# Rank sums behind the maxima, inputs in six buffers, expert weights loaded in the second layer

## The diff under test

The residual buffer xres and its 32 loads go; the input buffer xin gets six places in turn, and the residual is read from it. A load of xin waits in addition until the job six before it has used its residual. The expert weights are loaded in slots 18 to 25 instead of 4 to 11. The fixed block of padding rows is stored in slot 20 instead of behind the plan. In the second layer VectorE's three steps on ranks go from in front of the second, third and fifth maximum of a slot to behind the third, fourth and sixth, and GpSimd's masking of places follows. TensorE gets filler matmuls (7 behind the last projection, 7 behind the rank, 3 and 7 around the gate of the next slot, 32 behind the last rank). In the expert stage the last tile's statistics come before the inversion of the tile ahead.

```diff
+INPUTS = 6
-        xin = sb("xin", [P, 2, BLK, X1_ROW])
-        xres = sb("xres", [P, 2, BLK, D])
+        xin = sb("xin", [P, INPUTS, BLK, X1_ROW])
...
# SyncE, load_input(i, par, n, d)
                 if k >= 2:
                     hold(sp, x_turned, 2 * i + par + d - 1)
+                if k >= INPUTS:
+                    hold(sp, xb_ready, k - INPUTS + 1)
+                    if layer_of(k - INPUTS) == 1:
+                        hold(sp, row_tails, k - INPUTS - B + 1)
...
-            def load_residual(i, par, n):
-                if n >= 2:
-                    hold(sp, y_ready, 2 * i + par - 1)
-                    if layer_of(n - 2) == 1:
-                        hold(sp, row_tails, 2 * i + par - 1 - B)
-                if layer_of(n) == 0:
-                    src = x[2 * i + par]
-                else:
-                    src = x1_dram[2 * i + par - B][:, 0:D]
-                sp.dma_start(xres[:, par], src.rearrange("(b p) f -> p b f", p=P)).then_inc(xres_in[par], 16)
...
-                if is_job(n):
-                    load_residual(i, par, n)
+                if n == B + 4:
+                    hold(sp, consts_ready, CONST_STEPS)
+                    sp.dma_start(rows_dram[E * REGION:E * REGION + P], pad_rows[:]).then_inc(pads_out, 16)
...
# TensorE
-            def keep_busy(times):
+            def keep_busy(times, bank=ps_exp[0]):
                 for _ in range(times):
-                    nc.tensor.matmul(ps_exp[0][:], ident_b[:], ...)
+                    nc.tensor.matmul(bank[:], ident_b[:], ...)
...
                     if u == LATE_O[n <= B] + 1 and hf == 0 and is_job(n - 1):
                         project(i, par, n)
+                        if n == JOBS:
+                            pe.wait_ge(max_reduced, unit_base(JOBS, 1))
+                            keep_busy(7, ps_max[0])
...
                     if u == 6 and hf == 0 and is_job(n - 2) and layer_of(n - 2) == 1:
                         gate(i, par, n)
                     if u == 0 and hf == 0 and is_job(n - 3) and layer_of(n - 3) == 1:
                         rank(i, par, n)
+                        if n == JOBS + 1:
+                            keep_busy(7, ps_max[0])
+                    if u == 5 and hf == 0 and n == JOBS + 1:
+                        keep_busy(3, ps_max[0])
+                    if u == 6 and hf == 0 and n == JOBS + 1:
+                        keep_busy(7, ps_max[0])
...
             rank((JOBS + 2) // 2, 0, JOBS + 2)
+            keep_busy(32, ps_max[0])
...
# ScalarE
-                    if u == 4 and hf == 0 and 4 <= n < 4 + E:
-                        load_expert(n - 4)
+                    if u == 4 and hf == 0 and B + 2 <= n < B + 2 + E:
+                        load_expert(n - B - 2)
...
# VectorE
                 for u in range(8):
-                    if u in (1, 2, 4) and hf == 0 and is_job(n - 3) and layer_of(n - 3) == 1:
-                        place(i, par, n, u // 2)
                     if is_job(n + 1 + hf) and u < UNITS[layer_of(n + 1 + hf)]:
                         reduce_unit(i, par, n, hf, u)
+                    if u in (2, 3, 5) and hf == 0 and is_job(n - 3) and layer_of(n - 3) == 1:
+                        place(i, par, n, (u - 1) // 2)
...
             def expert_step(i, t):
                 if 0 <= t - 1 < TILES:
                     add_t(i, t - 1)
+                if t == TILES:
+                    statistics_t(i, t - 1)
+                    mean_var_t(i, t - 1)
                 if 0 <= t - 2:
                     invert_t(i, t - 2)
-                if 0 <= t - 1 < TILES:
+                if 0 <= t - 1 < TILES - 1:
                     statistics_t(i, t - 1)
                 if 0 <= t - 2:
                     out_t(i, t - 2)
-                if 0 <= t - 1 < TILES:
+                if 0 <= t - 1 < TILES - 1:
                     mean_var_t(i, t - 1)
...
# GpSimd: add_bias, make_rows and normalise_input read xin[:, job % INPUTS]; in step:
-                    if u == 1 and hf == 0 and is_job(n - 3) and layer_of(n - 3) == 1:
+                    if u == 3 and hf == 0 and is_job(n - 3) and layer_of(n - 3) == 1:
                         mask_places(i, par, n)
...
# SyncE, behind the plan
             pad_regions(sp, range(0, E, 2))
-            sp.dma_start(rows_dram[E * REGION:E * REGION + P], pad_rows[:]).then_inc(pads_out, 16)
             sp.wait_ge(plan_ready, 1)
```

More of the change, by code:

```diff
@@ L241, in seq_postln_kernel @@
         xin_in = [sem(f"xin_in{p}") for p in range(2)]
-        xres_in = [sem(f"xres_in{p}") for p in range(2)]
         parts_out = [sem(f"parts_out{p}") for p in range(2)]
@@ L353, in load_input @@
                     hold(sp, x_turned, 2 * i + par + d - 1)
+                if k >= INPUTS:
+                    hold(sp, xb_ready, k - INPUTS + 1)
+                    if layer_of(k - INPUTS) == 1:
+                        hold(sp, row_tails, k - INPUTS - B + 1)
                 if layer_of(k) == 0:
-                    src, to = x[2 * g + p], xin[:, p, :, 0:D]
+                    src, to = x[2 * g + p], xin[:, k % INPUTS, :, 0:D]
                 else:
                     hold(sp, x1_out[p], 16 * (g - B // 2 + 1))
-                    src, to = x1_dram[2 * g + p - B], xin[:, p]
+                    src, to = x1_dram[2 * g + p - B], xin[:, k % INPUTS]
                 sp.dma_start(to, src.rearrange("(b p) f -> p b f", p=P)).then_inc(xin_in[p], 16)
-            def load_residual(i, par, n):
-                if n >= 2:
-                    hold(sp, y_ready, 2 * i + par - 1)
-                    if layer_of(n - 2) == 1:
-                        hold(sp, row_tails, 2 * i + par - 1 - B)
-                if layer_of(n) == 0:
-                    src = x[2 * i + par]
-                else:
-                    src = x1_dram[2 * i + par - B][:, 0:D]
-                sp.dma_start(xres[:, par], src.rearrange("(b p) f -> p b f", p=P)).then_inc(xres_in[par], 16)
             def store_parts(i, par, n, d):
@@ L635, in turn_x @@
                     pe.wait_ge(xin_in[p], 16 * (i + 3))
-                    src = xin[:, p, :, 0:D]
+                    src = xin[:, k % INPUTS, :, 0:D]
                 else:
@@ L712, in rank @@
                 last.then_inc(ranked, 1)
-            def keep_busy(times):
+            def keep_busy(times, bank=ps_exp[0]):
                 for _ in range(times):
-                    nc.tensor.matmul(ps_exp[0][:], ident_b[:], shifted_b[:, 0:P].unsqueeze(1).to_broadcast([P, 4, P]),
+                    nc.tensor.matmul(bank[:], ident_b[:], shifted_b[:, 0:P].unsqueeze(1).to_broadcast([P, 4, P]),
                                      start=True, stop=True, skip_group_check=True)
@@ L1384, in add_bias @@
             def add_bias(i, par, n):
-                hold(pool, xres_in[par], 16 * (i + 1))
+                hold(pool, xin_in[par], 16 * (i + 1))
                 if n >= 1:
                     hold(pool, y_ready, 2 * i + par)
-                nc.gpsimd.tensor_tensor(xb[:], xres[:, par], bo_all[:, layer_of(n)].unsqueeze(1).to_broadcast([P, BLK, D]),
+                nc.gpsimd.tensor_tensor(xb[:], xin[:, n % INPUTS, :, 0:D], bo_all[:, layer_of(n)].unsqueeze(1).to_broadcast([P, BLK, D]),
                                         ALU.add).then_inc(xb_ready, 1)
@@ L1421, in normalise_input @@
                 for blk in range(BLK):
-                    ins = nc.gpsimd.tensor_scalar(xhat[:, blk], xin[:, p, blk, 0:D], xin[:, p, blk, D + 1:D + 2],
-                                                  xin[:, p, blk, D + 2:D + 3], ALU.mult, ALU.mult)
+                    ins = nc.gpsimd.tensor_scalar(xhat[:, blk], xin[:, (n + 4) % INPUTS, blk, 0:D], xin[:, (n + 4) % INPUTS, blk, D + 1:D + 2],
+                                                  xin[:, (n + 4) % INPUTS, blk, D + 2:D + 3], ALU.mult, ALU.mult)
                 ins.then_inc(xhat_ready, 1)
@@ L1432, in make_rows @@
                     hold(pool, rows_out[p], 32 * (g - B // 2))
-                nc.gpsimd.tensor_tensor(rows[:, p, :, D:2 * D], y[:], xres[:, p], ALU.add)
+                nc.gpsimd.tensor_tensor(rows[:, p, :, D:2 * D], y[:], xin[:, (n - 1) % INPUTS, :, 0:D], ALU.add)
                 nc.gpsimd.tensor_copy(rows[:, p, :, TOKEN_AT].bitcast(I32), token_no[:]).then_inc(row_tails, 1)
```

## The program it belongs to

```python
x = x + attention(x, Wq, Wk, Wv, Wo, bo, causal=True)     # 16 heads of 8
x = layernorm(x)                                          # end of the first layer
hn = layernorm(x) * ln1_g + ln1_b
r = x + attention(hn, wq, wk, wv, wo, bo1)                # second layer, not causal
hn2 = layernorm(r) * ln2_g + ln2_b
idx = argmax(hn2 @ gate_w + gate_b)                       # one of E = 8 experts for each token
mid = relu(hn2 @ w1[idx] + b1[idx])                       # F = 512
out = layernorm(r + mid @ w2[idx] + b2[idx])
```

## Where the time went without the edit

| what | before |
|---|---|
| time, median of 3 runs | 605.05 us |
| the profiled execution's own time | 603.84 us |
| its span in the profile | 601.8 us |
| busy: PE, DVE, ACT, POOL | 537.8, 476.7, 419.4, 407.0 us |
| first layer, 30 to 220 us: PE, DVE busy of 190 us | 185.74, 165.11 us |
| the same: busy share of the DMA engines | 0.79 |
| second layer, 240 to 420 us: PE, DVE busy of 180 us | 166.91, 161.92 us |
| 480 to 504 us: PE busy of 24 us, granted clock | 7.03 us, 0.65 |
| experts, 512 to 590 us: PE busy of 78 us | 75.11 us |
| L1164, first rank sum on DVE, one | 164 ns |
| L717, a filler matmul of 512 columns, median and longest | 389, 634 ns |
| residual loads (xres) in the trace's chain of waits | 4% of the span |

### Its profile

One profiled execution on the slowest core, in us unless ns is written; L12 is line 12 of the kernel. 1 busy time (PEld: TensorE's weight loads), 2 busy tenths in 40 slices (PEclk: granted clock), 3 DMA queues, 4 the chain that ended last, 5 costly groups with the idle time before them and its releaser, 6 DMA issues.

```text
span 601.8 us, 18854 instructions
## 1 busy us (share of the span) xinstructions
PE 537.8 (89%) x6051; PEld 331.1 (55%) x6052; DVE 476.7 (79%) x1352; ACT 419.4 (70%) x974; POOL 407.0 (68%) x899
## 2 busy tenths in 40 slices
PE   6999999999999998889999999999989934999991
PEld 3556666666665654444444444444444424899991
DVE  3777889988888989998898888888888252677772
ACT  2157777777776766678888888888877812887881
POOL 5357878878887987545666666666655651687773
PEclk9999999999999999999999999999999965999997
DMA  4767788898788766555555555556540015233310
GB/s 123 129 125 139 129 137 154 153 181 176 146 161 167 128 126 130 111 101 107 111 117 116 119 118 119 119 120 119 111 83 29 29 44 169 70 88 99 89 56 9
DMA packets 76794, 68.49 MB, mean 114 GB/s; under 512 B 11000, under 2 KB 67871, under 8 KB 76712
## 3 DMA queue, kind: packets, MB, share of 16 engines
q1 hardware_dynamic: 67784, 55.80, 46.6%
q10 hardware_dynamic: 6144, 5.27, 4.5%
q0 software_dynamic: 2784, 6.37, 3.0%
HBM read 44.26 MB, written 22.74 MB: 111 GB/s over the span
## 4 chain that ended last, share of the span: by engine, by line
PE 59%; DVE 13%; DMA 8%; issue 7%; POOL 5%; SPq 3%; ACT 3%; DVEq 0%; POOLq 0%
PE ps_max L533 13%; PE ps_acc L605 12%; DVE negmax L1020 8%; PE ps_max L812 5%; PE ps_x L655 4%; DMA xres<-in_L_attn_x_dram 4%; PE ps_acc L824 4%; PE ps_acc L679 3%; PE ps_mv L626 3%; DVE rest L1033 2%; PE ps_mv L824 2%; PE ps_max L541 2%; PE ps_exp L812 2%; DMA parts_dram<-parts 2%; POOL probs L1357 2%
## 5 line engine op out<-in xcount | busy, mean ns | idle before, releaser
L1020 DVE TENSOR_REDUCE negmax<-ps_max 128x2 f32<-128x512 f32 (+1 forms) x448 | 298.5, 680 | 53.3 <-PE ps_max L541 27.2
L850 ACT ACTIVATE probs<-ps_exp 128x512 f32<-128x512 f32 x448 | 254.3, 594 | 84.6 <-PE ps_exp L572 79.8
L533 PE MATMUL ps_max<-qk_ops 61*128 61x256 bf16 (+1 forms) x1024 | 163.3, 259 | 21.1 <-DVE negmax L1020 14.4
L572 PE MATMUL ps_exp<-qk_ops 64*128 64x256 bf16 (+1 forms) x1024 | 159.3, 260 | 0.9 <-ACT probs L850 0.6
L605 PE MATMUL ps_acc<-probs,v_aug 128*32 128x256 f32 (+1 forms) x2048 | 124.7, 359 | 2.1 <-POOL probs L1357 1.8
L533 PEld LDWEIGHTS ps_max<-qk_ops 61*128 61x128 bf16 x1024 | 60.3, 94 | 101.4 <-issue 46.2
L1357 POOL TENSOR_SCALAR_AFFINE_SELECT probs<-probs 128x256 f32<-128x256 f32 (+1 forms) x192 | 89.6, 482 | 12.3 <-ACT probs L850 10.5
L605 PEld LDWEIGHTS ps_acc<-probs,v_aug 128*32 128x32 f32 x2048 | 52.9, 109 | 49.8 <-issue 16.7
L1382 POOL TENSOR_TENSOR parts<-rest,parts 128x512 bf16<-128x512 f32 x32 | 37.1, 1159 | 40.6 <-ACT parts L898 38.6
L572 PEld LDWEIGHTS ps_exp<-qk_ops 64*128 64x128 bf16 x1024 | 61.2, 94 | 5.5 <-ACT probs L850 4.0
L541 PE MATMUL ps_max<-causal_g,shifted_b 64*128 64x128 bf16 (+1 forms) x384 | 59.3, 233 | 0.0
(11 more groups left out here) (147 smaller groups left out, 935.6 us busy)
## 6 DMA issues: line engine op xcount, KB each, us to landing
parts_dram<-parts SPq DMA_DIRECT2D x32, 384.0 KB, 3.8
qk_ops<-parts_dram SPq DMA_DIRECT2D x64, 192.0 KB
qk_ops<-parts_dram SPq DMA_DIRECT2D x64, 128.0 KB
trow<-rows_dram SPq DMA_DIRECT2D x39, 130.0 KB, 2.1
qk_ops<-parts_dram SPq DMA_DIRECT2D x64, 64.0 KB
x_dram<-yn SPq DMA_DIRECT2D x16, 131.0 KB, 4.5
xin<-x_dram SPq DMA_DIRECT2D x16, 131.0 KB, 2.4
xin<-in_L_attn_x_dram SPq DMA_DIRECT2D x16, 128.0 KB, 2.9
```

The costliest lines, as they stand in the source:

```text
L533: last = nc.tensor.matmul(bank[:, a * nk:(a + 1) * nk], q_ops[at:at + MAX_ROWS, r, h, blk * P:(blk + 1) * P], k_ops[at:at + MAX_ROWS, r, h ...
L572: last = nc.tensor.matmul(bank[:, w * nq:(w + 1) * nq], k_ops[at:end, r, h, kb * P:(kb + 1) * P], q_ops[at:end, r, h, q0:S], start=(w == 0 ...
L850: nc.scalar.activation(probs[:, hf, u], ps_exp[u % 2][:], ACT.Exp, scale=SCALE).then_inc(exp_done, 1)
L1020: nc.vector.tensor_reduce(dst, src, AX.X, ALU.max, negate=True).then_inc(max_reduced, 1)
```

## Measured

The edit saved 0.73% of the run time.

The kernel after takes 599.33 us (median of 12 runs, 598.69 to 602.67) beside 605.04 us before (median of 12 runs): a ratio of 0.9927 with a 95% interval from 0.9906 to 0.9947. The profiled execution took 598.72 us, and its span is 596.6 us.

A forecast was written before the change was run, and what follows sets the result against it. It took TensorE as nearly full in the first layer, VectorE as busy 161.9 of 180 us in the second. Terms -3 - 2 + 0.5 - 1.3 + 1.5 - 0.6 - 0.1 = -5.0 us gave 600.0 us, range 594.0 to 605.5.

The forecast's parts named there:

- the residual load of the first layer: First layer: dropping residual loads and moving expert weights out of its slots returns at most 4.2 us; 3 us taken.
- The rank sums behind a maximum: Second layer, VectorE: rank sums behind a maximum free a score bank earlier, 0.15 us in each of 13 slots, 2 us.
- expert loads in the second layer: Second layer: expert loads issued by ScalarE cost perhaps 0.5 us, set against the gain.
- seven fillers ahead of the gate: Between the last projection and the gate of the slot before: seven fillers delay the last residual addition, costing 1.5 us.
- The clock at the hand-over: Hand-over to the experts: slow clock loses 2.6 us; fillers may keep it up but may run out, so 1.3 us gained.
- one store fewer: Behind the plan: one pad store fewer saves 0.6 us.
- The last tile's statistics: Expert stage: taking the last tile's statistics earlier saves 0.1 us.

## Review

### Why the prediction was right in direction and size

The forecast was 600.0 us, by a sum of 5.0 us; 599.33 us were measured, 5.7 us less than before. That the sum came out so near is in part luck: the second layer returned nothing where 1.5 us had been forecast, and the fillers ahead of the last job's ranks cost at most 0.2 us where 1.5 us had been set against the gain. These two misses cancel. The stretches below are times between the residual additions, one for each of the 32 jobs, in one profiled execution of each kernel; a slot is the time from one addition to the next.

**The main cause is the residual load of the first layer.** Before, GpSimd waited for it up to 1.9 us at a time (9.5 us in all up to 230 us), because it was asked for late, only in the slot that needs it, and took 7.9 us to land. At jobs 1, 3, 5, 7, 9 and 11 GpSimd's addition began 0.07 us behind the landing. GpSimd also masks the exponentials that TensorE needs, so its waits stretched the slots: TensorE's largest wait for masked exponentials up to 230 us was 5.4 us in 12 pieces, and is 0.4 us in 2 after the change (in total, times, longest; before, then after):

```profile
PEld ps_acc L605 <- POOL probs L1357: 5.4, 12, 1.0
```

```profile
PEld ps_acc L598 <- POOL probs L1363: 0.4, 2, 0.2
```

The stretch from the first to the thirteenth residual addition fell from 157.03 to 153.20 us. With the six buffers alone, and the expert loads left where they were, it took 153.51 us and the kernel 600.2 us; with only the expert loads moved it took 154.17 us and the kernel 602.03 us. Each alone takes away most of the wait, as the load must be both late and slow to be waited for. It need not become much faster: with only the expert loads moved it still took 7.2 us, and the wait fell from 9.5 to 2.6 us. An input load of the same 128 KB took 2.2 us in that run. What made the residual load slow is then mostly something else than the expert loads, likely the operand loads issued on SyncE's queue just ahead of it; that was not tried by itself. Other transfers stayed slow with the six buffers alone (4.8 us for the parts), and it cost next to nothing, since hardly anything waited for them. I had taken 3 us of at most 4.2; it was 3.8. By the kernels' total times the six buffers alone (0.9896 of the time before, interval 0.9844 to 0.9948) cannot be told from the whole change (0.9927, interval 0.9906 to 0.9947).

**The rank sums behind a maximum: right for one slot, too many slots counted.** I took 0.15 us in each of 13 slots, 2 us. Plain slots of the second layer, those that took 14.96 us before, went to 14.80 us, and back to 14.96 with the old order put back. But only nine slots gained it. With the new order and the expert loads in the first layer, jobs 14 to 27 took 194.02 us instead of 195.41: 1.4 us.

**The step that failed first: that expert loads in the second layer cost perhaps 0.5 us, by ScalarE's issuing.** The cost lies elsewhere. Beside the expert loads GpSimd's scatters of rows land after 5.1 us in the median instead of 2.9, once after 6.4 us, and the next rows wait for their buffer: 4.0 us in six pieces, where the kernel before has no such wait. With the expert loads put back into the first layer the scatters land after 3.2 us, and the stretch from the fifteenth to the 28th residual addition takes 194.02 us instead of 195.42. So the move costs 1.40 us there, and the second layer's gain of 1.39 us is given back whole. The cost varies among the kernels, each with one profile. Worked out as the stretch less 194.02 us (new order of ranks) or less the 195.41 us of the kernel before (old order), it is (the kernel before and the one with the six buffers alone, both with early expert loads and the old order, took 195.41 us alike):

| order of the rank sums, expert loads in slots 18 to 25 | cost of the loads, us | longest slot from job 17 on, us |
|---|---|---|
| new, the kernel after | 1.40 | 15.95 |
| new, last 32 fillers alone | 1.33 | 16.15 |
| new, no fillers | 0.54 | 15.23 |
| old, all else as after | 0.71 | 15.21 |
| old, expert loads moved alone | 0.60 | 15.50 |

That the later sums, and so later scatters, make the long slot likelier fits these rows but is not shown by them: one run of three with the new order has none. The Trainium skill, "DMA: Bandwidth & Descriptors", section "SWDGE vs HWDGE vs iDMA", says that the queues of GpSimd and of the other engines end in the same transfer engines, which serve them in turn. The traces agree with it: the scatters are GpSimd's and the expert loads ScalarE's, and the scatters land later beside the loads, after 4.0 to 5.1 us in five kernels, than without them, after 2.9 to 3.2 us in three.

**The second step that failed: that seven fillers ahead of the gate cost 1.5 us.** I had them between the last projection and the gate of the job before, whose sums VectorE takes ahead of the last residual addition. I had read the wrong entry of LATE_O: in the second layer the projection stands at unit 7, behind the gate at unit 6. In the trace the addition begins at 481.98 us, right behind the projection's end at 481.94 us. From it to the copy of the last running places it takes 8.39 us with all fillers and 8.20 us without any. But it also took 8.18 and 8.03 us in two other kernels with all fillers, so the cost is 0.2 us at most.

**The clock at the hand-over: its price about right, the fillers' part not shown.** From the last places (VectorE's copy of the running places behind the last job) to the first tile's sum the time fell from 16.88 to 15.27 us. 0.49 us of it are the stores of padding rows, which land 6.92 instead of 7.41 us behind the last places, with one store fewer (I took 0.6). The other 1.1 us lie between the landing of the first tile's rows and the first tile's sum, and there they go by how long the clock was at 1.2 GHz:

| kernel | at 1.2 GHz in this stretch, us | rows' landing to first sum, us | last places to first sum, us |
|---|---|---|---|
| before, no fillers | 6.79 | 6.87 | 16.88 |
| all fillers, expert loads early | 6.21 | 6.63 | 16.71 |
| expert loads moved alone, no fillers | 5.95 | 6.55 | 16.53 |
| six buffers alone, no fillers | 3.98 | 5.72 | 15.99 |
| all else as after, no fillers | 3.62 | 5.72 | 15.18 |
| after, all fillers | 3.41 | 5.74 | 15.27 |
| all fillers, old order of the rank sums | 3.41 | 5.86 | 15.44 |
| after, last 32 fillers alone | 0.00 | 4.67 | 14.94 |

So the slow clock costs 2.2 us there in all; I had 2.6 us and took half. These runs do not show that the fillers brought back the half: without any it came back as well, and so it did with the six buffers alone, where nothing at the hand-over had been changed. With all fillers and the expert loads early it did not come back. Only the last 32 fillers alone kept the whole stretch at 2.4 GHz, in one profile. What differs is when the clock falls and rises. In the kernel after it fell at 481.4 us, just ahead of the first fillers, came back at 484.8 us, and was low once more from 501.8 to 505.3 us, after the fillers had run out. That 1.1 us came out near the forecast's 1.3 is therefore luck.

**The last tile's statistics** were to bring 0.1 us. From the first tile's sum to the end the kernel after took 91.01 us against 90.51. The five kernels with it took 90.7 to 91.0 us, the three without it 90.3 to 90.5; no gain is seen, and it was not tried by itself.

**The passage into the second layer, in none of the forecast's terms.** Jobs 12 to 14 took 27.20 us instead of 28.14. That is a pause of TensorE behind the projection of the fourteenth job: 0.87 us before, 0.05 us after. It goes from 0.05 to 1.67 us over the eight kernels, and without it the stretch is 27.15 to 27.28 us in seven of them; in the eighth, without fillers, the clock fell there too. The chain of waits names nothing for it. But in all eight the DMA records have a load of 16 KB of instructions there. It ended 0.1 us ahead of the projection in the kernel after and behind it in all others, and TensorE went on between 0.3 us before its end and 0.6 us behind it. That TensorE waits for its instructions there is likely, and not tested. The 0.8 us that the pause shrank by are not ascribed to the change, as it is 0.05 to 1.46 us long in kernels that have the same buffers and the same work there.

### What to carry to other kernels

A transfer costs time where something waits for it, and shortening it by little can be enough: reading a residual from a buffer that had been filled four slots earlier was worth 3.5 us with all other transfers left slow, and where it landed after 7.2 instead of 7.9 us, 2.9 us came back. Bulk loads moved out of one stage can be paid for in the next, where short transfers with two buffers are waited for; here 4 MB moved beside the row scatters cost 0.5 to 1.4 us and ate the gain of a better order. A gain at a place where the clock changes, or where TensorE pauses, has to be set against kernels that leave this place alone: here such kernels showed a like gain. With two changes that remove the same wait, measure each alone, since their gains do not add up (3.5 and 2.9 us gave 3.8).

### What the runs showed of the hardware

- The clock can fall in the midst of work. With the six buffers alone it was at 1.2 GHz from 39.45 to 42.87 us, though TensorE had been busy for 2.44 us between 36.04 and 39.45 us, and the first job's addition came at 56.83 instead of 55.0 to 55.6 us. Without fillers it did so at 222.0 us, where TensorE had been busy for 1.79 us since 218.6 us. "TensorE: Matmul & The Clock Gate" of the Trainium skill, section "Part 1: The HAM clock gate", names the slow clock as the default state, which activity releases. The rises agree with it: with the last 32 fillers alone the clock came back at 493.0 us, when TensorE had been busy without a break since 489.6 us. The two falls show that work with breaks in it did not always hold the fast clock.
- At the hand-over the clock was low for 23.89 us in the kernels before, with six buffers alone and with the expert loads moved alone, for 20.48 us in the kernel after without fillers, for twice 3.41 us in the kernel after, for 6.83 us with the expert loads early and for 10.24 us with the last fillers alone. What counted was where it was low: the way from the landing of the first tile's rows to the first sum took 6.87 us with 6.79 us of it at 1.2 GHz, and 4.67 us with none.
- A scatter of rows lands after 2.9 us in the median when the DMA engines are 0.58 busy (290 to 430 us of the kernel before), and after 5.1 us when they are 0.69 busy and two loads of 256 KB run in a slot (the kernel after).
- TensorE can stand still for up to 1.67 us where its chain shows no wait. In eight kernels the pause behind the fourteenth projection ended within 0.6 us of the end of a 16 KB instruction load.
